# Masking the units of an eight-choice feed-forward inside TensorE's sum

### Which function is being tuned?

```python
def _L2_ffn_ref(x, m1, m2, mb, w1, w2, b2):
    xf = x.reshape(-1, x_shape[-1])
    lr = xf @ m1                                          # 128 -> 64
    mask_logits = jnp.einsum('bl,lxy->bxy', lr, m2) + mb  # 64 -> 8 x 64
    quant_mask = jnp.argmax(mask_logits, axis=-1)         # the first of equals
    w = w1p[j, quant_mask]
    mid = jnp.einsum('ai,aji->aj', xf, w)
    relu = jax.nn.relu(mid)
    v = w2p[j, quant_mask]
    res = jnp.einsum('ai,aij->aj', relu, v) + b2
x = x + jnp.tanh(g_ffn[2]) * _L2_ffn_ref(_layernorm(x), ...)
```

### Which lines change?

A product is added ahead of the one with w1, in the same bank: `far`, the identity times 2^100, by `miss`, what `pick` leaves (zero at the chosen unit, negative at all others). The relu then gives zero wherever the unit wasn't chosen, and writes `hidc` itself; `keep` and its buffers are gone. `far` and `miss` are of the rounded float32 type. The sum with w1 (`middle`) is parted from the logits (`units`), and waits for `pick`. The loops over groups are written out, and the order of each engine's work is new. In short:

```diff
 def tensor(self, pe):
-        def units(t, c, gp, g):
+        def units(t):
             pe.wait_ge(s["lrT"], past["lrT"] + g + 1)
-            at_least(pe, s["hid"], t - 1, past["hid"])
-            pe.matmul(k.bank[2 + c % 2][:, :], k.lrT[gp][:, c * P:(c + 1) * P], k.m2, start=True, stop=True)\
-                .then_inc(s["logits"], 1)
-            pe.matmul(k.bank[4 + c % 2][:, :], k.hT[gp][:, c * P:(c + 1) * P], k.w1c, start=True, stop=True)\
+            at_least(pe, s["eq"], t - 1, past["eq"])
+            pe.matmul(k.bank[2 + t % 2][:, :], k.lrT[g % 2][:, c * P:(c + 1) * P], k.m2, start=True, stop=True)\
+                .then_inc(s["logits"], 1)
+        def middle(t):
+            pe.wait_ge(s["picked"], past["picked"] + t + 1)
+            at_least(pe, s["hid"], t - 1, past["hid"])
+            pe.matmul(k.bank[4 + t % 2][:, :], k.far, k.miss[t % 2], start=True, stop=False)
+            pe.matmul(k.bank[4 + t % 2][:, :], k.hT[g % 2][:, c * P:(c + 1) * P], k.w1c, start=False, stop=True)\
                 .then_inc(s["mid"], 1)
...
-                if c < 2:
-                    units(t + 2, c + 2, gp, g)
-                elif not last:
-                    units(t + 2, c - 2, 1 - gp, g + 1)
-                turn(t, c)
-                if c == 0 and not last:
-                    front(g + 1, 1 - gp)
-                multiply(t, c)
+        front(0)
+        low_rank(0)
+        units(0)
+        units(1)
+        middle(0)
+        for t in range(TILES):
+            g, c = divmod(t, TPG)
+            if t + 1 < TILES:
+                middle(t + 1)
+            turn(t)
+            if c == 0 and g + 1 < GROUPS:
+                front(g + 1)
+            if t + 2 < TILES:
+                units(t + 2)
+            if c == 0 and g + 1 < GROUPS:
+                low_rank(g + 1)
+            multiply(t)
 def scalar(self, act):
+            at_least(act, s["pT"], t - 1, past["pT"])
+            act.activation(k.hidc[t % 2][:, :], k.bank[4 + t % 2][:, :], ACT.Relu).then_inc(s["hid"], 1)
...
+            if t + 1 < TILES:
+                relu(t + 1)
+            turned_hidden(t)
+            if c == 0 and g + 1 < GROUPS:
+                turned(g + 1)
+                low_rank(g + 1)
 def vector(self, dve):
-        def keep(t, c):
-            dve.wait_ge(s["picked"], past["picked"] + t + 1)
-            dve.wait_ge(s["relu"], past["relu"] + t + 1)
-            at_least(dve, s["pT"], t - 1, past["pT"])
-            dve.scalar_tensor_tensor(out=k.hidc[c % 2][:, :], in0=k.eq[c % 2][:, :], scalar=0.0,
-                                     in1=k.relu[c % 2][:, :], op0=ALU.is_equal, op1=ALU.mult).then_inc(s["hid"], 1)
...
+        dve.tensor_scalar(k.far, CONST(k.const, "ident"), 2.0 ** 100, None, ALU.mult).then_inc(s["f2_far"], 1)
...
+            if t + 2 < TILES:
+                largest(t + 2)
+            if t >= 1:
+                add(t - 1)
+            if c == 1 and g + 2 <= GROUPS:
+                layer_stats(dve, k, g + 2, s["stats"])
+            elif c == 2 and g + 2 <= GROUPS:
+                normalise(g + 2)
+            if t + 2 < TILES:
+                peak(t + 2)
 def gpsimd(self, pool):
+            at_least(pool, s["mid"], t - 1, past["mid"])
...
-            pool.tensor_tensor(eq, eq, top, ALU.subtract).then_inc(s["picked"], 1)
+            pool.tensor_tensor(k.miss[t % 2].rearrange("p (j y) -> p j y", j=D1), eq, top, ALU.subtract)\
+                .then_inc(s["picked"], 1)
...
+            if t + 2 < TILES:
+                rank(t + 2)
+            if c == 1 and g + 2 <= GROUPS:
+                layer_rstd(pool, k, g + 2, s, past)
+            if t + 2 < TILES:
+                pick(t + 2)
 class Kernel:
-        self.relu = [ffn("relu0"), ffn("relu1")]
+        self.miss = [rounded(n, "work", F2_BUF.at[n][0], GT) for n in ("miss0", "miss1")]
+        self.far = rounded("far", "work", F2_BUF.at["far"][0], P)
```

More of the change, by code:

```diff
@@ L1663, in __init__ @@
             {n: GROUPS + 1 for n in ("stats", "rstd", "xn")} | {n: GROUPS for n in ("lnT", "hT", "lr", "lrT")}
-            | {n: TILES for n in ("logits", "mid", "eq", "ranked", "peak", "picked", "relu", "hid", "pT", "hidT", "out",
-                                  "X")})
+            | {n: TILES for n in ("logits", "mid", "eq", "ranked", "peak", "picked", "hid", "pT", "hidT", "out", "X")}
+            | {"f2_far": 1})
     def tensor(self, pe):
@@ L1669, in tensor, with front @@
         ident = CONST(k.const, "ident")
-        def front(n, np_):
+        def front(n):
             pe.wait_ge(s["xn"], past["xn"] + n + 1)
@@ L1676, in front, with low_rank, turn @@
             last.then_inc(s["lnT"], 1)
+        def low_rank(n):
             pe.wait_ge(s["hT"], past["hT"] + n + 1)
-            pe.matmul(k.bank[0][0:DL, :], k.m1, k.hT[np_][:, :], start=True, stop=True).then_inc(s["lr"], 1)
-        def units(t, c, gp, g):
+            pe.matmul(k.bank[0][0:DL, :], k.m1, k.hT[n % 2][:, :], start=True, stop=True).then_inc(s["lr"], 1)
+        def units(t):
+            g, c = divmod(t, TPG)
             pe.wait_ge(s["lrT"], past["lrT"] + g + 1)
+            at_least(pe, s["eq"], t - 1, past["eq"])
+            pe.matmul(k.bank[2 + t % 2][:, :], k.lrT[g % 2][:, c * P:(c + 1) * P], k.m2, start=True, stop=True)\
+                .then_inc(s["logits"], 1)
+        def middle(t):
+            g, c = divmod(t, TPG)
+            pe.wait_ge(s["picked"], past["picked"] + t + 1)
             at_least(pe, s["hid"], t - 1, past["hid"])
-            pe.matmul(k.bank[2 + c % 2][:, :], k.lrT[gp][:, c * P:(c + 1) * P], k.m2, start=True, stop=True)\
-                .then_inc(s["logits"], 1)
-            pe.matmul(k.bank[4 + c % 2][:, :], k.hT[gp][:, c * P:(c + 1) * P], k.w1c, start=True, stop=True)\
+            pe.matmul(k.bank[4 + t % 2][:, :], k.far, k.miss[t % 2], start=True, stop=False)
+            pe.matmul(k.bank[4 + t % 2][:, :], k.hT[g % 2][:, c * P:(c + 1) * P], k.w1c, start=False, stop=True)\
                 .then_inc(s["mid"], 1)
-        def turn(t, c):
+        def turn(t):
             pe.wait_ge(s["hid"], past["hid"] + t + 1)
@@ L1691, in turn, with multiply @@
             for f in range(4):
-                last = pe.transpose(k.bank[6][:, f * P:(f + 1) * P], k.hidc[c % 2][:, f * P:(f + 1) * P], ident)
+                last = pe.transpose(k.bank[6][:, f * P:(f + 1) * P], k.hidc[t % 2][:, f * P:(f + 1) * P], ident)
             last.then_inc(s["pT"], 1)
-        def multiply(t, c):
+        def multiply(t):
             pe.wait_ge(s["hidT"], past["hidT"] + t + 1)
@@ L1698, in multiply @@
             for f in range(4):
-                last = pe.matmul(k.bank[7 - 6 * (c % 2)][:, 0:P], k.hidcT[:, f * P:(f + 1) * P], k.w2c[:, f, :], start=(f == 0),
-                                 stop=(f == 3))
+                last = pe.matmul(k.bank[7 - 6 * (t % 2)][:, 0:P], k.hidcT[:, f * P:(f + 1) * P], k.w2c[:, f, :],
+                                 start=(f == 0), stop=(f == 3))
             last.then_inc(s["out"], 1)
[L1703 to L1706, removed]
@@ L1708, in body @@
-        def body(g, gp, first, last):
-            for c in range(TPG):
-                t = g * TPG + c
-                if c < 2:
-                    units(t + 2, c + 2, gp, g)
-                elif not last:
-                    units(t + 2, c - 2, 1 - gp, g + 1)
-                turn(t, c)
-                if c == 0 and not last:
-                    front(g + 1, 1 - gp)
-                multiply(t, c)
-        pe.wait_ge(k.loaded["f2"], 16 * k.loads["f2"])
-        run_groups(pe, prologue, body, lambda: None)
+        pe.wait_ge(k.loaded["f2"], 16 * k.loads["f2"])
@@ new lines, in tensor @@
+        pe.wait_ge(s["f2_far"], past["f2_far"] + 1)
+        front(0)
[4 more added lines that the diff above has]
+        for t in range(TILES):
+            g, c = divmod(t, TPG)
+            if t + 1 < TILES:
[8 more added lines that the diff above has]
+            multiply(t)
@@ L1723, in scalar, with turned, low_rank @@
     def scalar(self, act):
         k, s, past = self.k, self.s, self.past
-        def front(n, np_):
+        def turned(n):
             act.wait_ge(s["lnT"], past["lnT"] + n + 1)
-            act.activation(k.hT[np_][:, :], k.bank[0][:, :], ACT.Copy).then_inc(s["hT"], 1)
+            act.activation(k.hT[n % 2][:, :], k.bank[0][:, :], ACT.Copy).then_inc(s["hT"], 1)
+        def low_rank(n):
             act.wait_ge(s["lr"], past["lr"] + n + 1)
-            act.activation(k.lrT[np_][0:DL, :], k.bank[0][0:DL, :], ACT.Copy).then_inc(s["lrT"], 1)
@@ L1732, in relu @@
-        def relu(t, c):
+            act.activation(k.lrT[n % 2][0:DL, :], k.bank[0][0:DL, :], ACT.Copy).then_inc(s["lrT"], 1)
+        def relu(t):
             act.wait_ge(s["mid"], past["mid"] + t + 1)
[L1734 to L1751, removed]
+            at_least(act, s["pT"], t - 1, past["pT"])
+            act.activation(k.hidc[t % 2][:, :], k.bank[4 + t % 2][:, :], ACT.Relu).then_inc(s["hid"], 1)
```

(86 more changed lines are left out.)

### What did one profiled run look like?

The page is one execution under the profiler, slowest core; times in us unless marked ns, Lnnn a source line. Parts: engine busy times, 40 slices in busy tenths (PEclk is TensorE's granted clock), DMA queues, the critical chain, the costliest instruction groups (busy, mean ns, idle before and its releaser), DMA issues.

```text
span 2177.5 us, 43127 instructions
## 1 busy us (share of the span) xinstructions
PE 1791.1 (82%) x14929; PEld 1359.4 (62%) x14929; DVE 1431.4 (66%) x3912; ACT 826.8 (38%) x1388; POOL 426.1 (20%) x530
## 2 busy tenths in 40 slices
PE   6997788879999979971881677768984999999998
PEld 3665355567888856661660434434663988888888
DVE  5775677767767658871333767777877766666764
ACT  2553234423333336630440322215651444444443
POOL 3321233300000023325005134433320000000000
PEclk9998799989999989975995978889996999999999
DMA  2030000000000000410212100000000000000000
GB/s 95 12 131 2 1 2 1 2 1 1 0 0 0 0 15 16 164 58 36 63 39 60 53 1 1 0 10 16 17 2 1 1 1 0 0 0 0 0 0 40
DMA packets 24623, 45.77 MB, mean 21 GB/s; under 512 B 2080, under 2 KB 17056, under 8 KB 23200
## 3 DMA queue, kind: packets, MB, share of 16 engines
q1 hardware_dynamic: 22432, 39.64, 5.2%
q0 software_dynamic: 2048, 4.20, 0.6%
HBM read 34.53 MB, written 9.31 MB: 20 GB/s over the span
## 4 chain that ended last, share of the span: by engine, by line
PE 53%; DVE 20%; issue 10%; DVEq 7%; ACT 4%; POOL 3%; POOLq 1%; DMA 1%; ACTq 0%; SPq 0%
PE psum L120 5%; PE psum L1932 4%; PE psum L122 4%; PE psum L121 4%; PE psum L1180 4%; PE psum L223 3%; PE psum L211 3%; PE psum L199 3%; PE psum L1921 3%; PE psum L193 2%; PE psum L250 2%; DVE psum L435 2%; DVEq L434 2%; DVE work L2013 2%; PE psum L1404 2%
## 5 line engine op out<-in xcount | busy, mean ns | idle before, releaser
L603 POOL TENSOR_TENSOR rstd<-veps,minus_half 128x4 f32<-128x4 f32 x70 | 70.9, 1012 | 1039.9 <-DVE veps L596 735.1
L1972 ACT ACTIVATE work<-psum 128x384 f32<-128x384 f32 (+1 forms) x192 | 102.8, 536 | 274.1 <-PE psum L122 267.2
L433 DVE TENSOR_REDUCE top<-psum 128x16 f32<-128x1024 f32 x128 | 156.1, 1220 | 53.6 <-PE psum L199 52.9
L1932 PE MATMUL psum<-arena_a,work 128*128 128x128 f32 x1408 | 189.2, 276 | 0.0
L366 ACT ACTIVATE work<-psum 128x1024 f32<-128x1024 f32 x128 | 131.4, 1026 | 147.8 <-DVE psum L435 147.0
L557 POOL TENSOR_SCALAR work<-work,const,zero 128x512 f32<-128x512 f32 x240 | 187.3, 801 | 0.0
L2013 DVE TENSOR_TENSOR work<-psum,work 128x384 f32<-128x384 f32 (+1 forms) x192 | 117.6, 612 | 99.8 <-PE psum L122 83.7
L359 ACT ACTIVATE work<-psum 128x512 f32<-128x512 f32 x256 | 138.8, 595 | 113.0 <-PE psum L211 112.7
L1932 PEld LDWEIGHTS psum<-arena_a,work 128*128 128x128 f32 x1408 | 172.9, 192 | 0.2 <-ACT work L1980 0.2
L120 PE MATMUL psum<-f_high,hx_high 128*128 128x448 f32 (+2 forms) x384 | 156.0, 406 | 20.4 <-DVEq L114 20.4
L435 DVE TENSOR_TENSOR psum<-psum,top 128x1024 f32<-128x1024 f32 x128 | 157.8, 1233 | 9.5
(11 more groups left out here) (303 smaller groups left out, 3538.9 us busy)
## 6 DMA issues: line engine op xcount, KB each, us to landing
work<-ctx_t_dram SPq DMA_DIRECT2D x32, 256.0 KB, 2.9
arena_b<-f_w_dram SPq DMA_DIRECT2D x2, 2048.0 KB, 11.6
arena_a<-f_w_dram SPq DMA_DIRECT2D x2, 2016.0 KB, 20.1
arena_a<-f_w_dram SPq DMA_DIRECT2D x2, 1536.0 KB, 10.2
work<-f_b_dram SPq DMA_DIRECT2D x1, 2560.0 KB, 10.7
X<-x_dram SPq DMA_DIRECT2D x1, 2048.0 KB, 12.5
work<-ctx_n_dram SPq DMA_DIRECT2D x8, 256.0 KB, 3.5
out_dram<-X SPq DMA_DIRECT2D x1, 2048.0 KB, 6.3
```

Source lines behind the costliest of these rows:

```text
L1932: last = pe.matmul(k.bank[6][:, 0:P], k.hid3T[n % 2][:, f * P:(f + 1) * P], self.chunks[n][1][:, f, :], start=(n == 0 and f == 0), stop=(n ...
```

### How fast was the old version?

| what | value |
|---|---|
| time, median of 3 launches | 2181.78 us (2181.11 to 2181.91) |
| the profiled execution: time, span | 2179.53 us, 2177.5 us |
| busy over the span: TensorE, VectorE, ScalarE, GpSimd | 1791.1, 1431.4, 826.8, 426.1 us |
| granted TensorE clock over the span, share of full speed | 0.917 |
| the changed stretch, about | 1254 to 1463 us of the span |
| `layer_stats` there, once in four tiles (1359.08 to 1360.64) | 1.6 us |
| `normalise` there, once in four tiles (1365.51, for four instructions) | 1.8 us |
| the share of `keep` (L1793) in the chain of waits from 1250 to 1475 us | 15.0% |

### Did it help?

The kernel now needs 6.1% more time.

The kernel with the change takes 2314.86 us (2312.63 to 2316.01) against 2181.85 us: the ratio is 1.061, 95% interval 1.059 to 1.063, so it is 133 us slower. The forecast was 2270 us, between 2230 and 2310; the direction held, the time lies above the range.

What follows compares the result with a forecast made beforehand. The prediction took a loop from TensorE through the mask and back as the bound: 8.6 us a tile, 77 us more over 32 tiles, plus some 20 for TensorE's lower clock. It named 2270 us, between 2230 and 2310.

Steps and rivals of the forecast that it cites:

- a loop through the mask: Changed stage: middle(t+2) needs the mask made from units(t+2) through largest, rank, peak and pick, with only multiply(t) beside it.
- The forecast's other side: Changed stage: queues run far enough ahead that the loop hides behind multiply, gaining VectorE's 1.6 us a tile; 2145 us; faster 4%.
- The loop's length at full clock: Changed stage: loop pieces and signals make 7.7 us; with VectorE's extra work and next-group pieces, 8.6 us a tile.
- The forecast price of statistics and normalising ahead of the peak: VectorE, two tiles of four: 1.6 and 1.8 us, mostly longer than rank covers, adding about 0.7 us a tile on average.
- this part of the forecast: Changed stage: the loop at 8.6 us a tile at full clock costs 77 us more over 32 tiles.
- The term that was mis-sized: the clock: TensorE in the loop: 2.8 us a tile, a third of tiles at half clock, adding some 20 us.
- 1.6 us a tile off VectorE: Changed stage: the masking product that goes away, median 1.64 us, frees VectorE of about 1.6 us a tile.
- The rounded float32 product of 512 columns: TensorE, each tile: the added masking product, priced at 0.4 us against 1.02 for the float32 one.

### Why the forecast had the direction right and the size too small

**The main cause, as forecast: a loop through the mask.** The kernel became 133 us slower. The forecast said that TensorE now does the masked sum of tile t+1, the transposes of t, the logits of t+2, and then can't do the masked sum of t+2 before reduce, comparison, rank, peak and pick of that tile have run, with only one small piece of work beside them. That is what the chain of waits shows, link by link. With that order alone changed (logits ahead of the masked sum, all work kept) the kernel took 2199.5 us instead of 2314.9, and the stage 215.8 us instead of 327.7. TensorE takes its instructions in order, so a wait at the head of a tile's work also holds back the logits, which don't need the mask. The forecast's other side, that TensorE and VectorE would run far enough ahead to hide the loop, didn't come: TensorE waited for `pick` ahead of each of the 32 masked sums, 127.7 us in all.

**The loop's length at full clock: right, slightly high.** 8.6 us a tile were forecast. With TensorE kept at 0.96 to 1.00 of its full clock by useless products put into its wait, a tile took 8.5 us on average, and 7.4 where nothing else is in the loop, against 7.7 forecast. The forecast price of statistics and normalising ahead of the peak was about 0.7 a tile on average; they lengthened their tiles by 1.85 and 1.02 us at full clock (9.27 and 8.44 against 7.42), 0.7 a tile over four. With the clock kept up, the stage took 285.4 us, 73 more than before the change, where this part of the forecast was 77. Normalising took 1.8 us in the kernel before, where GpSimd's pick ran beside it, and 1.1 here, where nothing did. The addition to X went the other way: median 1.10 us instead of 0.29, for it now starts while GpSimd runs rank. All but its last 0.15 us is covered by rank (rank ends at 1368.22, the addition at 1368.37). By the Trainium skill (SBUF — State Buffer, Terms, "shared port pair"), VectorE and GpSimd lock one pair of ports for whole instructions; the trace agrees: the addition takes 1.10 us beside GpSimd's 1.26 and 0.29 alone.

**The term that was mis-sized: the clock.** The forecast let a third of the tiles run at half clock and gave that 20 us; by its own 2.8 us of TensorE a tile, doubled in a third of 32 tiles, it would be 30. And it was nearer to three tiles of four: the granted clock in the stage was 0.72, and 25 of the 32 far products took 0.79 to 0.80 us, the value at half clock, and 7 took 0.50. In the loop, TensorE's four pieces take 5.1 us at half clock (1382.85 to 1387.94) and 2.7 at full (1362.73 to 1365.42). Keeping the clock up with useless products took 43 us off the kernel, twice the forecast term, and that is a lower bound, for some of its tiles still ran at the lower clock. The reasoning was right that a TensorE which waits in a loop is granted a lower clock, which makes the loop longer. A third is about the share of half clock in the kernel before (granted clock 0.83 in the stage), whose TensorE was busy for 72% of it; in the loop it was busy for 59%.

**The term that was missing: code of a stage that wasn't touched.** The change to VectorE's program, the written-out loops above all, moved the last stage's loop in its code by 87 instructions. The forecast looked at the changed stage alone and had no term for this. Since then VectorE stood still for 2.5 us at each of the five jumps back of the loop, 12.5 us, and the stretch from the next attention to the end took 726.0 instead of 710.3 us. With 64 idle instructions put ahead of it, and nothing else changed, that stretch took 710.6 us, and the instruction loads fell from 78 packets to 53 (51 before the change). The Trainium skill (Runtime: NRT & Kernel Launch, Instruction fetch mechanics) says that code is fetched in blocks of 16 KiB, 256 instructions, with two blocks held, and that a taken branch to a block outside of them has to wait for a fetch. The trace agrees as far as it goes: the stall is at the loop's jump back and is missing where the loop is left, and a loop of 305 listed instructions touches two blocks or three by where it begins. That it is three here was not seen directly. Counted from the program's first listed instruction, the loop would touch two blocks in all three programs (it begins behind 3626 others before the change, 3713 after it, and 3777 with the idle instructions). For three in the changed kernel alone, blocks would have to begin some 80 to 125 places off from that count; so the place of the code is shown as the cause, and the blocks are argued.

**What the change gained.** The forecast took 1.6 us a tile off VectorE. It lost 33 us of busy time in the stage (159.9 to 126.9), 1.0 a tile: `keep` had taken 51.5 us, but the addition to X grew from 9.3 to 33.5. That brought nothing. Even with the loop opened and the code moved, the kernel took 2184.5 us, 0.14% over the kernel before. There, in 135 us of the stage, TensorE waits 20.0 us for ScalarE's copy of the transposed units, 11.4 for `pick` and 8.3 for another copy of ScalarE; before the change it waited 14.0 us for the first of these and 16.5 for `keep`. One wait has taken the place of another. ScalarE's program takes the relu of the next tile ahead of that copy, and the relu waits for the masked sum, which now comes later; that this is why the first wait grew is argued, not shown. Whether the other order there would make the masking pay was not tried.

**The account.** 2314.9 to 2199.5 us by TensorE's order, and to 2184.5 with the code's place as well; the masking product itself cost 13.4 us of the stage within the loop, and the clock at least 43 us of the loop's price. These last two are parts of the order's 115, not additions to it. Against the forecast: its terms, 77 for the loop and 20 for the clock, add up to 2279 us, not to the 2270 it named. The loop at full clock cost 73, the clock 42 in the stage and the code's place 16, and some 2 lie ahead of the stage. (The time named for the other side, 2145 us, doesn't follow either: 1.6 us a tile would give 2131.) That the direction and the loop's length came out is no luck, for the chain of waits and the altered order bear out the mechanism.

### What carries over to other kernels?

When a mask, a scale or any late operand moves from a side engine into the product's own sum, follow one tile from the product back to itself through every engine's program order; if the late operand is asked for ahead of work that starts the next operand's making, the stages no longer overlap, however low the busy shares are. Price such a loop with TensorE at its lower clock: here three tiles of four ran at it, and filling the wait brought the full clock back. And when loops are written out, compare the stages behind them in the trace: a loop that isn't touched may begin at a place where each jump back stalls, as here for 2.5 us.

### What was not expected of the hardware?

- Work put into TensorE's waiting time made the kernel 43 us faster: five float32 products of 384 columns a tile raised the granted clock from 0.73 to 0.96 and more, and shortened each pass of the loop by 1.5 us.
- A shift of code by 64 instructions was worth 15 us in the last stage, with a whole attention stage between it and the changed one; the stall was 2.5 us for each jump back of a loop.
- The rounded float32 product of 512 columns shows as 0.50 us at full clock and 0.79 at half, but costs less in the chain, since the next product starts before its end: without it, like tiles of the loop were shorter by 0.23 us at full clock (9.04 instead of 9.27) and 0.43 at half (9.39 instead of 9.81). The forecast had priced it at 0.4.
